# The last stage of a mixture-of-experts kernel: three of eight token groups gated by ScalarE and added by GpSimd

## The edit

Groups 1, 3 and 5 take another route: ScalarE multiplies each of the eight rows of tiles by its gate, in place in the load's buffer, and GpSimd adds the two halves to `x` in two instructions of 128x1024. VectorE keeps groups 0, 2, 4, 6 and 7. SyncE issues the stores of groups 1, 3 and 5, after all loads; ScalarE issues the other five, three of them between its scalings. The loops are written out.

```diff
+    by_pool = (1, 3, 5)
+    by_dve = tuple(g for g in range(G) if g not in by_pool)
...
+        def wait_added(eng, g):
+            if g in by_pool:
+                eng.wait_ge(pool_added, by_pool.index(g) + 1)
+            else:
+                eng.wait_ge(dve_added, GT * (by_dve.index(g) + 1))
         @block.sync
         def _(sp):
-            for r in range(R):
-                load(r, r, False)
-            with sp.Fori(1, G // R) as q:
-                for r in range(R):
-                    load(R * q + r, r, True)
+            for g in range(G):
+                if g >= R:
+                    wait_added(sp, g - R)
+                sp.dma_start(got[:, g % R, :, :, :], y_rows[g]).then_inc(got_in[g % R], 16)
+            for g in by_pool:
+                wait_added(sp, g)
+                sp.dma_start(out_rows[g], k.x[:, GT * g:GT * (g + 1), :]).then_inc(pool_stored, 16)
+            sp.wait_ge(pool_stored, 16 * len(by_pool))
         @block.scalar
         def _(act):
-            with act.Fori(0, G) as g:
-                act.wait_ge(added, GT * (g + 1))
-                act.dma_start(out_rows[bass.ds(g, 1)].rearrange("o p t d -> p (o t) d"), k.x[:, bass.ds(GT * g, GT), :]
-                              ).then_inc(stored, 16)
-            act.wait_ge(stored, 16 * G)
+            def scale(g):
+                act.wait_ge(got_in[g % R], 16 * (g // R + 1))
+                for t in range(GT):
+                    for a in range(TOP):
+                        y = got[:, g % R, t, a, :]
+                        last = act.activation(y, y, ACT.Copy, scale=k.pair_gate[:, a, GT * g + t:GT * g + t + 1])
+                last.then_inc(scaled, 1)
+            def store(g):
+                wait_added(act, g)
+                act.dma_start(out_rows[g], k.x[:, GT * g:GT * (g + 1), :]).then_inc(stored, 16)
+            for g in by_pool:
+                scale(g)
+                store(g - 1)
+            for g in by_dve[len(by_pool):]:
+                store(g)
+            act.wait_ge(stored, 16 * len(by_dve))
+        @block.gpsimd
+        def _(pool):
+            for n, g in enumerate(by_pool):
+                pool.wait_ge(scaled, n + 1)
+                xg = k.x[:, GT * g:GT * (g + 1), :]
+                pool.tensor_tensor(xg, xg, got[:, g % R, :, 0, :], ALU.add).then_inc(pool_half_added, 1)
+                pool.wait_ge(pool_half_added, n + 1)
+                pool.tensor_tensor(xg, xg, got[:, g % R, :, 1, :], ALU.add).then_inc(pool_added, 1)
         @block.vector
         def _(dve):
-            with dve.Fori(0, G // R) as q:
-                for r in range(R):
-                    g = R * q + r
-                    dve.wait_ge(got_in[r], 16 * (q + 1))
...
+            for n, g in enumerate(by_dve):
+                dve.wait_ge(got_in[g % R], 16 * (g // R + 1))
...
```

More of the change, by code:

```diff
@@ L945, in _, with combine @@
             job_second(Job(0, JOBS - 1))
-def combine(nc, k, dram, name, stores):
+def combine(nc, k, dram, name):
     R = 4
+    by_pool = (1, 3, 5)
+    by_dve = tuple(g for g in range(G) if g not in by_pool)
     with ExitStack() as ctx:
@@ L953, in combine @@
         got_in = [nc.alloc_semaphore(f"{name}_got_in{r}") for r in range(R)]
-        added = nc.alloc_semaphore(f"{name}_added")
         half_added = nc.alloc_semaphore(f"{name}_half_added")
+        dve_added = nc.alloc_semaphore(f"{name}_dve_added")
+        scaled = nc.alloc_semaphore(f"{name}_scaled")
+        pool_half_added = nc.alloc_semaphore(f"{name}_pool_half_added")
+        pool_added = nc.alloc_semaphore(f"{name}_pool_added")
         stored = nc.alloc_semaphore(f"{name}_stored")
+        pool_stored = nc.alloc_semaphore(f"{name}_pool_stored")
         block = ctx.enter_context(nc.Block())
@@ L975, in _ @@
+            sp.wait_ge(pool_stored, 16 * len(by_pool))
         @block.scalar
         def _(act):
-            if not stores:
-                return
-            with act.Fori(0, G) as g:
-                act.wait_ge(added, GT * (g + 1))
-                act.dma_start(out_rows[bass.ds(g, 1)].rearrange("o p t d -> p (o t) d"), k.x[:, bass.ds(GT * g, GT), :]
-                              ).then_inc(stored, 16)
-            act.wait_ge(stored, 16 * G)
+            def scale(g):
[5 more added lines that the diff above has]
+                last.then_inc(scaled, 1)
@@ L985, in _ @@
         @block.vector
         def _(dve):
-            with dve.Fori(0, G // R) as q:
-                for r in range(R):
-                    g = R * q + r
-                    dve.wait_ge(got_in[r], 16 * (q + 1))
[L991 to L998, removed]
+            for n, g in enumerate(by_dve):
+                dve.wait_ge(got_in[g % R], 16 * (g // R + 1))
+                for a, done in ((0, half_added), (1, dve_added)):
+                    for t in range(GT):
+                        if a:
+                            dve.wait_ge(half_added, GT * n + t + 1)
+                        xt = k.x[:, GT * g + t, :]
+                        dve.scalar_tensor_tensor(out=xt, in0=got[:, g % R, t, a, :],
+                                                 scalar=k.pair_gate[:, a, GT * g + t:GT * g + t + 1],
+                                                 in1=xt, op0=ALU.mult, op1=ALU.add).then_inc(done, 1)
@@ L1755, in macaron @@
                 if part == parts[-1]:
-                    combine(nc, k, dram, f"{part}_combine", True)
+                    combine(nc, k, dram, f"{part}_combine")
         if parts[-1] == "attn":
```

## What the kernel has to compute

```python
x = x + 0.5 * _L0_ffn_ref(_layernorm(x), ...)
x = x + _L0_attn_ref(_layernorm(x), ...)
x = x + 0.5 * _L0_ffn_ref(_layernorm(x), ...)
# inside _L0_ffn_ref:
topk_probs, topk_idx = jax.lax.top_k(router_probs, TOP_K)
...
mixed = jnp.einsum('ted,te->td', expert_out, weights)
return (shared_out + mixed).reshape(b, s, d)
```

## The kernel as it stood

| what | value |
|---|---|
| median of 3 runs | 1334.59 us (1334.0 to 1334.7) |
| the profiled execution's own time | 1329.31 us |
| its span | 1327.6 us |
| busy over the span: PE / DVE / ACT / POOL | 1127.0 / 928.0 / 675.1 / 525.5 us |
| last stage, first load issued | 1290.07 us after the span's start |
| last stage, one VectorE update (128x256) | 476 ns, 64 of them |
| last stage, all other engines' arithmetic | 0 us |

### Profiler output for the unedited kernel

One profiled execution on the slowest core, in us unless ns is written; L12 is line 12 of the kernel. 1 busy time (PEld: TensorE's weight loads), 2 busy tenths in 40 slices (PEclk: granted clock), 3 DMA queues, 4 the chain that ended last, 5 costly groups with the idle time before them and its releaser, 6 DMA issues. The chain is left out here.

```text
span 1327.6 us, 22312 instructions
## 1 busy us (share of the span) xinstructions
PE 1127.0 (85%) x7009; PEld 1010.4 (76%) x7009; DVE 928.0 (70%) x1847; ACT 675.1 (51%) x1124; POOL 525.5 (40%) x530
## 2 busy tenths in 40 slices
PE   4899799999995389989989988769997999999930
PEld 4888699888995267777777777668986998889930
DVE  5799756665563677987987976777995666666517
ACT  3353366666672155455555456333443666666610
POOL 3200336766763333243243232232004377777520
PEclk9599899999998599999999999956998999999975
DMA  6100236566661300000000000031003465666529
GB/s 226 64 1 17 74 123 201 190 189 195 201 187 64 128 32 33 32 0 32 32 0 32 0 1 1 1 114 46 1 16 92 142 201 190 193 202 190 171 73 351
DMA packets 88136, 133.90 MB, mean 101 GB/s; under 512 B 9060, under 2 KB 57096, under 8 KB 88072
## 3 DMA queue, kind: packets, MB, share of 16 engines
q1 hardware_dynamic: 68256, 87.84, 20.1%
q0 software_dynamic: 14976, 40.91, 9.7%
q10 hardware_dynamic: 4840, 4.36, 1.0%
HBM read 100.05 MB, written 33.03 MB: 100 GB/s over the span
## 5 line engine op out<-in xcount | busy, mean ns | idle before, releaser
L371 POOL DMA_INDIRECT ffn_rows_in<-xn_rows,slot_tokens x156 | 176.3, 1130 | 255.5 <-issue 246.7
L873 PE MATMUL ffn_out_ps<-ffn_w_hi,ffn_h_hi 128*128 128x256 f32 x880 | 254.0, 289 | 7.8 <-DVE ffn_w_lo L243 7.7
L873 PE MATMUL ffn_out_ps<-ffn_w_lo,ffn_h_hi 128*128 128x256 f32 x880 | 250.1, 284 | 0.0
L873 PE MATMUL ffn_out_ps<-ffn_w_hi,ffn_h_lo 128*128 128x256 f32 x880 | 250.0, 284 | 0.0
L379 POOL DMA_INDIRECT slot_y<-ffn_rows_out,slot_outs x156 | 166.2, 1066 | 155.6 <-DVE ffn_rows_out L596 117.2
L491 ACT ACTIVATE ffn_h_hi<-ffn_h 128x512 fp32r<-128x512 f32 (+1 forms) x248 | 139.5, 585 | 126.7 <-PE ffn_out_ps L873 126.6
L565 DVE TENSOR_TENSOR ffn_h_lo<-ffn_h,ffn_h_hi 128x512 fp32r<-128x512 f32 (+1 forms) x248 | 148.1, 627 | 74.0 <-ACT ffn_h_hi L491 73.5
L873 PEld LDWEIGHTS ffn_out_ps<-ffn_w_hi,ffn_h_hi 128*128 128x128 f32 x880 | 169.9, 193 | 11.0 <-DVE ffn_w_lo L243 8.7
L873 PEld LDWEIGHTS ffn_out_ps<-ffn_w_lo,ffn_h_hi 128*128 128x128 f32 x880 | 170.1, 193 | 0.6
L873 PEld LDWEIGHTS ffn_out_ps<-ffn_w_hi,ffn_h_lo 128*128 128x128 f32 x880 | 169.9, 193 | 0.0
L482 ACT ACTIVATE ffn_h<-ffn_hid_ps,job_b 128x512 f32<-128x512 f32 (+1 forms) x184 | 112.2, 622 | 84.9 <-PE ffn_hid_ps L860 72.6
(11 more groups left out here) (285 smaller groups left out, 2667.6 us busy)
## 6 DMA issues: line engine op xcount, KB each, us to landing
ffn_w_in<-in_rw SPq DMA_DIRECT2D x92, 512.0 KB, 3.6
xn_rows<-ffn_early SPq DMA_DIRECT2D x16, 512.0 KB, 2.9
attn_expert_out<-slot_y SPq DMA_DIRECT2D x8, 1024.0 KB, 5.6
ffn_combine_got<-slot_y SPq DMA_DIRECT2D x8, 1024.0 KB, 9.8
ffn_b_in<-in_rb SPq DMA_DIRECT2D x46, 128.0 KB, 4.0
x<-in_x SPq DMA_DIRECT2D x4, 1024.0 KB, 6.9
out_x<-x ACTq DMA_DIRECT2D x8, 512.0 KB, 9.1
ffn_rows_in<-xn_rows,slot_tokens POOLq DMA_INDIRECT x156, 3.4
```

Of the source, the lines that this page charges most:

```text
L371: pool.indirect_dma_start(rows_in[j.at][:, t, :], None, dram["xn_rows"], bass.IndirectOffsetOnAxis(ap=k.slot_tokens[:, j.cols + t:j.cols + ...
L873: last = pe.matmul(out_ps[:, t // 2, (t % 2) * D:(t % 2 + 1) * D], h[:, c, t * P:(t + 1) * P], w2[:, c, :], start=(c == 0 and n == 0 and t ...
```

## Measured

About level: a run takes 0.36% more time than it did.

The changed kernel took 1337.27 us (median of 21 runs, 1333.79 to 1340.06), the kernel before 1332.76 us beside it (21 runs, 1329.35 to 1334.94). The ratio is 1.0036, with an interval of [1.0028, 1.0044]: some 4.8 us more, where "within 0.2%" was the likeliest case. The 1334.59 us from which the forecast set out was the median of the first three of these 21 runs.

A forecast was written before the change was run, and what follows sets the result against it. The prediction took the DMA engines, not VectorE, to bound the last stage. From 1334.59 us, 1.5 us won at the end less 1 us of DMA idle made 0.5 us less: 1334.1 us, range 1332.0 to 1337.5.

The forecast's parts named there:

- within 0.2%: Whole kernel: the forecast's case of a time within 0.2% of the kernel before, given chance 0.62.
- 1.5 us won: End of the last stage: stores of groups 1, 3 and 5 fill a DMA hole of about 1.5 us.
- 1 us lost: Last stage near 1306: loads of groups 5, 6 and 7 wait for groups 1 and 3; about 1 us DMA idle.
- the longer route: Last stage, groups 1, 3, 5: eight ScalarE scalings (3.3 us) and two GpSimd adds (4.9 us), 8.2 us against 3.26.
- VectorE was off the path: Last stage: VectorE's 25.7 us hide behind some 32 us of transfers; the 9.8 us taken are off the path, except the end.
- The hole in the transfers near the end: After the last load (1320.0) the last store waits for the 3.26 us add; DMA row falls, about 1.5 us.
- The sum: Last stage: 1.5 us from the filled hole less 1 us of DMA idle, 0.5 us less.
- the sentence on the other side: Last stage: GpSimd's adds take twice as long beside VectorE (about 4.8 us), time about 1343 us; slower by over 0.2%: 0.22.

## Afterwards

### Why the prediction was wrong

It forecast 1334.1 us, a gain of 0.5 us, as 1.5 us won less 1 us lost. The kernel came out 0.36% slower (1337.27 against 1332.76 us), and its last stage, from the first load to the end, 4.5 us longer (42.0 against 37.5). That 1337.27 lies inside the forecast's range, 1332.0 to 1337.5, is luck: the forecast set out from 1334.59 us for the kernel before, and from there the range reached up by 2.9 us, where the kernel lost 4.5.

**The main cause: loads waited for buffers that came free late, and the DMA engines ran dry, down to 2 GB/s in one slice.** Two things made the buffers late, and in the stage they cost about the same: a collision of GpSimd with VectorE, 3.0 us, and the longer route of the three groups, 3.1 us. Together they come to 6.1 us, where the forecast's sum had 1.

**The collision.** GpSimd's adds and VectorE's updates hold each other up. Beside an add an update took up to 2.57 us in place of 0.47, and the add itself, 2.34 to 2.41 us, did not change. The eight updates of group 2 took 11.6 us instead of 3.3, and the load of group 6 waited for them. With memsets of the same length in place of the adds (groups 1, 3 and 5 not added) the updates were back at 0.48 us and the stage at 39.0 us, 3.0 less. Six adds on a separate buffer, put into the kernel before, where no load, update or store waits for them, lengthened its stage from 37.5 to 45.2 us, 6.4 of the 7.7 us through VectorE. So it is the GpSimd add, which reads SBUF, that collides, not a memset, which only writes it, and no shared buffer is needed. The Trainium skill says so on the page "SBUF — State Buffer", section "Who interferes with whom": a VectorE instruction with two SBUF inputs contends with a GpSimd instruction that reads SBUF, and not with one that only writes it. The measured 2.57 and 0.48 us agree.

No run varied the inputs of VectorE's instruction, but the trace of the kernel before has some with a single one. A BATCH_NORM_STATS2 with one tensor input (line 1231) took 407 to 429 ns, though 28 of the 32 ran beside GpSimd's multiplication of line 1177. A TENSOR_SCALAR with one tensor input (line 546) did take 2.43 us beside GpSimd's subtraction of line 243, against 0.41 in the median. So one input is not always safe.

**What was right.** VectorE was off the path, and relieving it won nothing: with memsets and eight buffers, and five groups on VectorE, the stage took 36.3 us, and 35.9 with all eight on it. The hole in the transfers near the end (1.5 us by the forecast) could be filled: with the new order of stores alone, and all arithmetic on VectorE, the stage took 35.9 us, 1.6 less than before. For this no work had to move. The loops were written out in the same run and were not tried apart from the order.

**The step that failed.** The sum took VectorE's own groups as untouched: it delays groups 1 and 3 and not group 2, so the load of group 6 had no delay of its own. The collision stood only in the sentence on the other side, and there with the wrong loser: GpSimd's adds were to take twice as long beside VectorE. In the changed kernel GpSimd kept its time and VectorE lost, 11.6 us for group 2 in place of 3.3. It belonged in the sum, and the trace of the kernel before had it. The same update of 128x256 runs there in the attention stage; it took 479 ns in the median, and 2.59 us where it met a GpSimd subtraction of 128x1024 (a line of the tile view, then two of the timeline):

```profile
L1223 DVE SCALAR_TENSOR_TENSOR x<-attn_expert_out,pair_gate,x x64: 450/479/2590, 440.3 to 746.1; 128x256 f32 x40, 128x256 f32<-128x256 f32 x24
...
460.50 2.43 POOL L1210 TENSOR_TENSOR attn_wo_lo<-attn_wo_scaled,attn_wo_hi 128x1024 fp32r<-128x1024 f32 x1
...
460.62 2.59 DVE L1223 SCALAR_TENSOR_TENSOR x<-attn_expert_out,pair_gate,x 128x256 f32<-128x256 f32 x1
```

Elsewhere in the same stage (start, length, engine, line):

```profile
626.97 1.03 POOL L1177 TENSOR_TENSOR attn_steps_hi<-attn_upto,attn_decay_hi 128x512 fp32r<-128x512 f32 x1
627.09 1.46 DVE L1365 TENSOR_TENSOR attn_o_gated<-attn_o,attn_o_rstd 128x512 f32<-128x512 f32 x1 [0.16 <-issue]
627.97 1.48 POOL L1177 TENSOR_TENSOR attn_steps_lo<-attn_upto,attn_decay_lo 128x512 fp32r<-128x512 f32 x1
```

and, by shape, two VectorE groups of the same operation, size and number of inputs (count | busy us, mean ns):

```profile
L1365 DVE TENSOR_TENSOR attn_o_gated<-attn_o,attn_o_rstd 128x512 f32<-128x512 f32 x32 | 34.0, 1062 | 15.2 <-issue 15.0
L1357 DVE TENSOR_TENSOR attn_o<-attn_o,attn_gate 128x512 f32<-128x512 f32 x32 | 21.8, 680 | 0.0
```

Line 1365 takes 1062 ns on average and line 1357 takes 680. The instance at 627.09 took 1.46 us next to a GpSimd multiplication, and the GpSimd instruction after it 1.48 us instead of 1.04. Of the 32 instances of line 1365 the 15 that met line 1177 took 1.45 to 1.53 us, and the other 17 took 0.68 or 0.69. Two like groups with unlike means were the hint.

**A term that was too small.** The longer route (scaling, then adding, 8.2 us forecast; group 1 took 1307.39 - 1299.11 = 8.3) was to cost about 1 us of idle DMA. With the collision taken out by memsets the stage was 39.0 us, against 35.9 with VectorE doing everything in the same order of loads and stores: 3.1 us. The route itself was forecast well: group 1 was to be free near 1306 and group 3 near 1311; counted from the same first load (1290.07), the memset kernel freed them at 1306.5 and 1311.9. What was too small was the price of the wait: the load of group 7 went out 21.85 us after the first in place of 18.75, 3.1 us later. That this cost goes through the waits of the loads is shown by eight buffers in place of four: with memsets the stage fell to 36.3 us.

The account of the stage: 1.6 us won by the order of the stores, 3.1 us lost by buffers that come free late on the longer route, 3.0 us lost by the collision, together 4.5 us more. The two losses are not independent: with eight buffers, where no load waits, the collision is worth 41.0 - 36.3 = 4.7 us, and there it is GpSimd that loses, with one add held up to 7.86 us. Each of these figures is from one profiled execution. Of the time itself less can be said: the memset kernel's ratio to the kernel before, 1.0024 [1.0011, 1.0037], overlaps that of the changed kernel, 1.0036 [1.0028, 1.0044]; with eight buffers the two intervals lie apart, 1.0023 [1.0011, 1.0034] with adds and 0.9976 [0.9964, 0.9988] with memsets.

### What to carry to other kernels

Before work moves from VectorE to GpSimd, see whether both will read SBUF at once and VectorE above all with two inputs: then the work need not run side by side, it can take turns, here 2.57 us for an update of 0.47 us. Look in the profile at hand for the same VectorE instruction beside a GpSimd one, and compare its longest time with its median; here that showed 2.59 against 0.48 us before anything was changed. Ask of every engine off the critical path which buffers it releases: a route that is 5 us longer per group cost 3.1 us here, and 2.7 of them were gone once no load waited for its buffers. And where transfers bound a stage, look first at their order; putting three stores behind the loads filled the hole without moving any arithmetic.

### What was not expected of the hardware

- The turn goes by instruction: a long update per add, 2.57 us beside adds of 1024 columns (2.4 us), 0.94 us beside adds of 256 (0.90 us each, up from 0.72 for the shortest).
- The waiting engine can be GpSimd, and for long. With updates of VectorE following each other without a gap, one add of 2.34 us took 7.86 us in the kernel with eight buffers, and one took 14.4 us in the kernel before with adds put in. Both ended 2.2 us after VectorE's last update, so they seem to have got in only when VectorE had stopped. Why the two took turns in one stretch and VectorE kept GpSimd out in another was not tried.
- ScalarE read and wrote the load buffers all the while and kept its 0.49 us per scaling; a GpSimd memset beside VectorE cost neither of them anything that the trace shows (2.32 us and 475 to 485 ns).
